# Windowed attention and a top-2 mixture of experts: each weight slice gathered in two halves, second products six units behind first ones

**Profile.** How to read it: one execution, slowest core, us unless ns; L and a number is a source line. 1 busy time by engine, 2 the same in 40 slices (tenths; PEclk the granted TensorE clock), 3 DMA queues, 4 the chain that set the end, 5 groups by cost and what they waited for, 6 DMA issues and landing times.

```text
span 1822.2 us, 44086 instructions; the slowest of 8 cores (1768.2 to 1822.2 us)
## 1 busy us (share of the span) xinstructions
PE 1573.5 (86%) x17561; PEld 1110.2 (61%) x17561; DVE 414.6 (23%) x837; ACT 643.5 (35%) x2028; POOL 442.2 (24%) x464
## 2 busy tenths in 40 slices
PE   3899999998299988997999998898897999999942
PEld 3466666664267666765776766676675676677600
DVE  0266767766500000000000000000000000000155
ACT  1365566564033322332332332232232233233245
POOL 2000000000333322332332332333232233332151
PEclk9899999997599999999999999999999999999955
DMA  9474111117801896299279599449969729910096
GB/s 156 65 129 89 43 48 48 37 37 124 151 18 29 136 177 133 58 173 185 53 137 187 135 175 173 99 84 185 175 111 184 150 54 173 224 40 15 36 300 253
DMA packets 78184, 217.53 MB, mean 119 GB/s; under 512 B 42730, under 2 KB 49754, under 8 KB 69794
## 3 DMA queue, kind: packets, MB, share of 16 engines
q0 software_dynamic: 65312, 173.16, 53.5%
q1 hardware_dynamic: 12674, 41.56, 6.0%
HBM read 1400.62 MB, written 33.03 MB: 787 GB/s over the span
## 4 chain that ended last, share of the span: by engine, by line
PE 61%; DMA 23%; issue 5%; DVE 5%; ACT 3%; DVEq 1%; another core or an unknown queue 1%; POOL 1%; ACTq 0%; POOLq 0%; SPq 0%
PE ps_h L402 24%; PE ps_y L413 23%; DMA Wsl<-we,widx 18%; PE ps_qk L276 6%; PE ps_sc L306 3%; DMA wqkv_b<-wqkv 3%; PE ps_pt L348 2%; DMA out<-outb 1%; DVE stats L460 1%; DVE probsT L466 1%; PE ps_qk L282 1%; ACT probs_u L759 1%; PE ps_av L323 1%; ACT fsq L795 1%
## 5 line engine op out<-in xcount | busy, mean ns | idle before, releaser
L402 PE MATMUL ps_h<-xT,Wsl 128*128 128x128 bf16 x9984 | 623.8, 222 | 82.0 <-DMA Wsl<-we,widx 76.0
L402 PEld LDWEIGHTS ps_h<-xT,Wsl 128*128 128x128 bf16 x9984 | 593.5, 99 | 155.5 <-issue 100.2
L786 ACT ACTIVATE hs<-ps_h,b1g 128x128 bf16<-128x128 f32 x1248 | 356.8, 368 | 860.3 <-PE ps_h L402 814.2
L413 PE MATMUL ps_y<-Wsl,hs 128*128 128x512 bf16 x2496 | 600.3, 384 | 1.0 <-ACT hs L786 0.5
L891 POOL DMA_INDIRECT Wsl<-we,widx x312 | 308.8, 990 | 824.3 <-PE ps_y L413 791.7
L413 PEld LDWEIGHTS ps_y<-Wsl,hs 128*128 128x128 bf16 x2496 | 234.0, 99 | 231.2 <-issue 16.8
L678 DVE COPY xT<-ps_h 128x1024 bf16<-128x1024 bf16 x39 | 27.0, 692 | 866.6 <-PE ps_h L391 866.6
L460 DVE TENSOR_REDUCE stats<-ps_sc 128x1 f32<-128x384 f32 x256 | 141.3, 556 | 181.1 <-PE ps_sc L310 80.2
L276 PE MATMUL ps_qk<-xT_S,wqkv_b 128*128 128x128 bf16 x2176 | 134.4, 221 | 28.9 <-DMA mask_b<-maskr 28.4
L759 ACT ACTIVATE probs_u<-ps_sc,stats 128x384 bf16<-128x384 f32 x256 | 147.4, 583 | 28.5 <-DVE stats L460 19.9
L276 PEld LDWEIGHTS ps_qk<-xT_S,wqkv_b 128*128 128x128 bf16 x2176 | 125.1, 99 | 29.0 <-issue 29.0
(11 more groups left out here) (128 smaller groups left out, 643.7 us busy)
## 6 DMA issues: line engine op xcount, KB each, us to landing
ys<-yo SPq DMA_DIRECT2D x39, 512.0 KB
Wsl<-we POOLq DMA_DIRECT2D x8, 2048.0 KB
xch<-xh SPq DMA_DIRECT2D x16, 512.0 KB, 3.3
out<-outb SPq DMA_DIRECT2D x16, 512.0 KB, 7.7
wqkv_b<-wqkv POOLq DMA_DIRECT2D x6, 1024.0 KB, 30.9
Wsl<-we,widx POOLq DMA_INDIRECT x312
xT_S<-xt POOLq DMA_DIRECT2D x18, 256.0 KB, 3.8
x<-x1r SPq DMA_DIRECT2D x16, 256.0 KB, 2.0
```

The lines of the kernel that those rows point to most:

```text
L402: mm = t.matmul(ps_h[TURN_U[n] % 2][:, c, :], Wsl[:, wsl(k), FS * dc + 128 * c:FS * dc + 128 * (c + 1)], xT[:, b % RXT, dc, :], start=(dc ...
L413: mm = t.matmul(ps_y[:, b % 3, 512 * dh:512 * (dh + 1)], hs[:, n % 3, c, :], Wsl[:, wsl(k), 8 * FS + D * c + 512 * dh:8 * FS + D * c + 512 ...
L786: a = s.activation(out=hs[:, n % 3, c, :], in_=ps_h[TURN_U[n] % 2][:, c, :], func=AF.Gelu, bias=b1g[:, b % RB1, 4 * k + c:4 * k + c + 1])
```

**Old kernel.**

| | before |
|---|---|
| time, median of 3 runs | 1839.45 us (1824.75 to 1845.22) |
| the profiled execution's own time | 1823.74 us |
| its span, slowest core | 1822.2 us |
| spans of the eight cores | 1768.2 to 1822.2 us |
| PE busy | 1573.5 us (86%) |
| POOL busy | 442.2 us (24%) |
| gathers of weights (L891) | 312, 308.8 us of POOL, 990 ns each |
| share of the chain that ended last: first products, second products, gathers of weights | 24%, 23%, 18% |

**Reference program.**

```python
x = L0_attn_x                                      # [2, 8192, 1024]
x = _layernorm(x + _L0_attn_ref(x, L0_attn_w_qkv)) # 16 heads, window 128, its two neighbours
# _L0_ffn_ref: 8 experts, d_ff 4096, top 2
gate_probs = jax.nn.softmax(jnp.einsum('bsd,de->bse', x, Wg) + bg)
topk_probs, topk_idx = jax.lax.top_k(gate_probs, 2)
topk_probs = topk_probs / jnp.sum(topk_probs, axis=-1, keepdims=True)
onehot = jax.nn.one_hot(topk_idx, 8, dtype=x.dtype)
weights = jnp.einsum('bske,bsk->bse', onehot, topk_probs)
h = jax.nn.gelu(jnp.einsum('bsd,edf->bsef', x, W1) + b1, approximate=False)
y = jnp.einsum('bsef,efd->bsed', h, W2) + b2
out = _layernorm(x + jnp.einsum('bsed,bse->bsd', y, weights))
```

**Modification.** The table of weights in DRAM has rows of half the length: for each slice, 128 rows of W1 and then 128 of W2. Each half of a slice has its own semaphore and its own gather, 624 instead of 312. The first product waits for W1 alone, the second for W2 alone. The gather of W1 is issued when the first product is done, that of W2 when the second is done. The second product of unit n - 6 is now run behind the first product of unit n, instead of that of unit n - 1; in a unit with a transpose, it runs between the transpose and the first product. `hs` has 8 buffers instead of 3, taken from a pad in SBUF.

```diff
+LD = 6
+RH = LD + 2
...
-    s_wld = [sem(f"s_wld{i}") for i in range(NSL)]
+    s_wld = [[sem(f"s_wld{i}_{j}") for j in range(2)] for i in range(NSL)]
...
-    hs = sb(stk_D, "hs", [128, 3, 4, TB], BF16)
+    hs = sb(stk_D, "hs", [128, RH, 4, TB], BF16)
...
         def up(n):
             b, k = UNITS[n]
-            t.wait_ge(s_wld[k], 16 * (b + 2))
+            t.wait_ge(s_wld[k][0], 16 * (b + 2))
...
         def down(n):
             b, k = UNITS[n]
+            t.wait_ge(s_wld[k][1], 16 * (b + 2))
             t.wait_ge(s_gel, n + 1)
...
-            up(n)
-            if n >= 1:
-                down(n - 1)
-        down(NUN - 1)
+
+            if n in FLIP_AT and n >= LD:
+                down(n - LD)
+                up(n)
+            else:
+                up(n)
+                if n >= LD:
+                    down(n - LD)
+        for n in range(NUN - LD, NUN):
+            down(n)
...
-            if n >= 3:
-                s.wait_ge(s_dn, n - 2)
+            if n >= RH:
+                s.wait_ge(s_dn, n - RH + 1)
...
-        def weights(b, s):
-            g.indirect_dma_start(out=Wsl[:, wsl(s), :], out_offset=None, in_=wed[:, :],
-                                 in_offset=bass.IndirectOffsetOnAxis(ap=widx[:, b, s:s + 1], axis=0),
-                                 bounds_check=last_w, oob_is_err=False).then_inc(s_wld[s], 16)
+        def weights(b, s, i):
+            g.indirect_dma_start(out=Wsl[:, wsl(s), 8 * FS * i:8 * FS * (i + 1)], out_offset=None, in_=wed[:, :],
+                                 in_offset=bass.IndirectOffsetOnAxis(ap=widx[:, b, 2 * s + i:2 * s + i + 1], axis=0),
+                                 bounds_check=last_w, oob_is_err=False).then_inc(s_wld[s][i], 16)
...
-        for n in range(NUN):
-            b, k = UNITS[n]
+        for n in range(NUN + LD):
+            b, k = UNITS[n] if n < NUN else (NB, 1)
...
             if b + 1 < NB:
-                g.wait_ge(s_dn, n + 1)
-                weights(b + 1, k)
+                g.wait_ge(s_u, n + 1)
+                weights(b + 1, k, 0)
+            if n >= LD:
+                b, k = UNITS[n - LD]
+                if b + 1 < NB:
+                    g.wait_ge(s_dn, n - LD + 1)
+                    weights(b + 1, k, 1)
```

More of the change, by code:

```diff
@@ L100, in build_nc @@
     b2d = nc.dram_tensor("b2", [NEXP, D], F32, kind="ExternalInput").ap()
-    wed = nc.dram_tensor("we", [NEXP * NSL * 128, 16 * FS], F32, kind="ExternalInput").ap()
+    wed = nc.dram_tensor("we", [NEXP * NSL * 2 * 128, 8 * FS], F32, kind="ExternalInput").ap()
     cstd = nc.dram_tensor("cst", [128, 256], F32, kind="ExternalInput").ap()
@@ L166, in build_nc @@
     ge = sb(P, "ge", [128, NCH], F32)
-    widx = sb(P, "widx", [128, NB, NSL], U32)
+    widx = sb(P, "widx", [128, NB, 2 * NSL], U32)
     xidx = sb(P, "xidx", [128, NB], U32)
@@ L177, in build_nc @@
     K_E, K_E8, K_W, K_B1, K_P = cst[:, 0:8], cst[:, 8:16], cst[:, 16:32], cst[:, 32:32 + NB], cst[:, 72:73]
-    K_SP, K_ONE, K_THR, K_I = cst[:, 80:88], cst[:, 88:96], cst[:, 96:112], cst[:, 128:256]
+    K_SP, K_ONE, K_THR, K_I = cst[:, 80:96], cst[:, 96:104], cst[:, 104:120], cst[:, 128:256]
     def stc(c):
@@ L226, in build_nc @@
     xT = sb(stk_D, "xT", [128, RXT, 8, TB], BF16)
-    hs = sb(stk_D, "hs", [128, 3, 4, TB], BF16)
+    hs = sb(stk_D, "hs", [128, RH, 4, TB], BF16)
     yo = sb(stk_D, "yo", [128, 2, D], F32)
-    sb(stk_D, "pad", [128, 1952], F32)
+    sb(stk_D, "pad", [128, 672], F32)
     stk_E = ExitStack()
@@ L412, in down @@
                 for c in range(4):
-                    mm = t.matmul(ps_y[:, b % 3, 512 * dh:512 * (dh + 1)], hs[:, n % 3, c, :],
+                    mm = t.matmul(ps_y[:, b % 3, 512 * dh:512 * (dh + 1)], hs[:, n % RH, c, :],
                                   Wsl[:, wsl(k), 8 * FS + D * c + 512 * dh:8 * FS + D * c + 512 * (dh + 1)],
@@ L638, in dve @@
         v.drain()
-        v.scalar_tensor_tensor(out=same, in0=eb, scalar=float(128 * NSL), in1=same, op0=ALU.mult, op1=ALU.add)
+        v.scalar_tensor_tensor(out=same, in0=eb, scalar=float(256 * NSL), in1=same, op0=ALU.mult, op1=ALU.add)
         v.drain()
-        v.tensor_tensor(out=g2, in0=same.unsqueeze(2).to_broadcast([128, NB, 8]),
-                        in1=K_SP.unsqueeze(1).to_broadcast([128, NB, 8]), op=ALU.add)
+        g3 = rb[:, 1:3, :].rearrange("p a b -> p (a b)")[:, 0:NB * 16].rearrange("p (b e) -> p b e", e=16)
+        v.tensor_tensor(out=g3, in0=same.unsqueeze(2).to_broadcast([128, NB, 16]),
+                        in1=K_SP.unsqueeze(1).to_broadcast([128, NB, 16]), op=ALU.add)
         v.drain()
-        v.tensor_copy(out=widx[:], in_=g2).then_inc(s_tab, 1)
+        v.tensor_copy(out=widx[:], in_=g3).then_inc(s_tab, 1)
         v.wait_ge(s_inv, 1)
@@ L684, in dve @@
                 flipped(FLIP_AT[n])
-            if n >= 1 and UNITS[n - 1][1] == NSL - 1:
-                yrows(UNITS[n - 1][0])
-        yrows(NB - 1)
+            if n >= LD and UNITS[n - LD][1] == NSL - 1:
+                yrows(UNITS[n - LD][0])
+        for n in range(NUN - LD, NUN):
+            if UNITS[n][1] == NSL - 1:
+                yrows(UNITS[n][0])
         for g in range(2):
@@ L782, in act @@
             s.wait_ge(s_u, n + 1)
-            if n >= 3:
-                s.wait_ge(s_dn, n - 2)
+            if n >= RH:
+                s.wait_ge(s_dn, n - RH + 1)
             for c in range(4):
-                a = s.activation(out=hs[:, n % 3, c, :], in_=ps_h[TURN_U[n] % 2][:, c, :], func=AF.Gelu,
+                a = s.activation(out=hs[:, n % RH, c, :], in_=ps_h[TURN_U[n] % 2][:, c, :], func=AF.Gelu,
                                  bias=b1g[:, b % RB1, 4 * k + c:4 * k + c + 1])
@@ L853, in w_part, with first @@
                         in_=wqkv[:, w0:w0 + 512].rearrange("(c p) f -> p c f", p=128)).then_inc(s_w[kind][half], 16)
+        def first(s):
+            for i in range(2):
+                g.dma_start(out=Wsl[:, wsl(s), 8 * FS * i:8 * FS * (i + 1)],
+                            in_=wed[128 * (2 * s + i):128 * (2 * s + i + 1), :]).then_inc(s_wld[s][i], 16)
         x_chunk(0)
@@ L876, in pool @@
                 e0_slice = c - 6
-                g.dma_start(out=Wsl[:, wsl(e0_slice), :],
-                            in_=wed[128 * e0_slice:128 * (e0_slice + 1), :]).then_inc(s_wld[e0_slice], 16)
-        last_x, last_w = g.to_reg(TPC - 1), g.to_reg(NEXP * NSL * 128 - 1)
+                first(e0_slice)
+        last_x, last_w = g.to_reg(TPC - 1), g.to_reg(NEXP * NSL * 2 * 128 - 1)
         last_b, last_y = g.to_reg(NEXP * 128 - 1), g.to_reg(NB * TB - 1)
@@ L883, in pool @@
         for s in range(3, 6):
-            g.dma_start(out=Wsl[:, wsl(s), :], in_=wed[128 * s:128 * (s + 1), :]).then_inc(s_wld[s], 16)
+            first(s)
         g.wait_ge(s_av, NPAIR)
@@ L906, in pool @@
         bias(0)
-        g.wait_ge(s_wld[0], 16)
-        weights(0, 0)
+        g.wait_ge(s_wld[0][0], 16)
+        weights(0, 0, 0)
         g.wait_ge(s_x1st, 16 * NCH)
@@ L913, in pool @@
         bias(1)
-        for s in range(1, NSL):
-            g.wait_ge(s_wld[s], 16)
-            weights(0, s)
-        for n in range(NUN):
-            b, k = UNITS[n]
+        for s in range(NSL):
+            for i in range(2):
+                if s or i:
+                    g.wait_ge(s_wld[s][i], 16)
+                    weights(0, s, i)
+        for n in range(NUN + LD):
+            b, k = UNITS[n] if n < NUN else (NB, 1)
             if k == 0 and b + 2 < NB:
@@ L959, in make_in_maps @@
     w2 = np.asarray(L0_ffn_W2, dtype=np.float32).reshape(NEXP, NSL, FS // 128, 128, D)
[L960 to L963, removed]
+    we = np.empty((NEXP, NSL, 2, 128, 8 * FS), np.float32)
+    we[:, :, 0] = w1.transpose(0, 3, 2, 1, 4).reshape(NEXP, NSL, 128, 8 * FS)
+    we[:, :, 1] = w2.transpose(0, 1, 3, 2, 4).reshape(NEXP, NSL, 128, 8 * FS)
+    we = we.reshape(NEXP * NSL * 2 * 128, 8 * FS)
     b1 = np.ascontiguousarray(np.asarray(L0_ffn_b1, dtype=np.float32).reshape(NEXP, DFF // 128, 128)
@@ L972, in make_in_maps @@
     cst[:, 72] = np.arange(128)
-    cst[:, 80:88] = np.arange(128)[:, None] + np.arange(0, 1024, 128)
-    cst[:, 88:96] = 1.0
-    cst[:, 96:112] = np.arange(0, TPC, TB)
+    cst[:, 80:96] = np.arange(128)[:, None] + np.arange(0, 2048, 128)
+    cst[:, 96:104] = 1.0
+    cst[:, 104:120] = np.arange(0, TPC, TB)
     cst[:, 128:256] = np.arange(-128, 0)
```

**Predicted.** TensorE was taken as the bound, 312 units of 3.51 us (1095 us), plus waits for gathered weights while DMA is full. Gain 76 + 39 - 20 = 95 us, so 1839 - 95 = 1744 us, range 1718 to 1790.

**Effect.** Change in run time: +1.7%.

| | before | after |
|---|---|---|
| time, median of 5 executions each | 1839.45 us (1824.75 to 1950.88) | 1884.94 us (1853.69 to 2057.48) |
| the profiled execution's own time | 1823.74 us | 1901.15 us |
| its spans, cores 0 to 3 | 1793.0 to 1822.2 us | 1815.2 to 1899.6 us |
| its spans, cores 4 to 7 | 1768.2 to 1798.6 us | 1743.5 to 1771.7 us |
| POOL busy, slowest core | 442.2 us | 755.4 us |

The kernel became slower: the ratio is 1.0172, with a 95% interval of 1.0094 to 1.0251. The ratios here leave out executions in which one die ran clearly slower than the other; the profiled one of after is such an execution, but the same split stands in the two that the ratio keeps (1853.69 and 1876.73 us: cores 0 to 3 took 1810.0 to 1875.2 us, cores 4 to 7 1745.2 to 1777.1 us).

What follows compares the result with a forecast made beforehand.

Steps and rivals of the forecast that it cites:

- The step that failed: GpSimd: 312 extra gathers cost about 1 us each, in a 3.51 us unit with room; nothing added to TensorE.
- The mechanism that was right: Weight gathers on DMA: an expert's 16.8 MB need about 113 us; the time for them grows from about 95 to 123 us.
- The term that was mis-sized: TensorE's waits for weights: 76 us of waits plus 39, less 20 for experts with few blocks, a gain of 95 us.
- the whole 123 us: Time for one expert's gathers after the change: some 21 + 8 + 6 units, against about 113 us needed.
- 148: DMA rate left for weights, in GB/s: 176 GB/s at share 0.99, against 28 GB/s between experts.
- 18 us late of the 26 allowed: Gather queue: falls behind about 2.5 us per slice, ending some 18 us late of 26, so nearly all waits go.
- The rival that was named: Cores slow each other at memory or half-length gathers move slower; waits stay, about 1850 us; slower by over 1%: 0.03.

Runs made afterwards that it cites:

- both with added gathers: Kernel before plus 304 gathers that move nothing, of 128 rows in one run (1899.47 us, ratio 1.0222) and 16 rows in the other (1892.99 us, ratio 1.0295).

**Why the prediction was wrong.**

The prediction was 1744 us, faster with a chance of 0.90. The kernel took 1884.94 us, and the ratio was 1.017 (1.009 to 1.025), slower.

**The main cause.** Cutting each gather in two doubled the number of gathers that GpSimd issues, from 312 to 624, of which 512 move nothing because the expert stays the same. On the four cores of one die this held TensorE up: single matmuls of a group started 0.2 to 4.0 us late, with no wait of the program between them (the hold-up). In the changed kernel that idle time is 56.7 to 121.7 us on cores 0 to 3 (2.6 to 8.4 us before) and nothing on cores 4 to 7. Two runs from either side show it. With all of the change kept and only gathers left out that move nothing on any core (352 instead of 624), the kernel took 1792.57 us, a ratio to before of 0.974 (0.965 to 0.983). With the kernel before left as it was and 304 gathers added that move nothing, it took 1899.47 us, a ratio of 1.022 (1.011 to 1.034), with 48.4 to 64.5 us of the same idle on four cores. The idle is the evidence of this second run and not its time: 304 plain transfers of 16 KB cost the kernel before as much (ratios 1.025 from GpSimd, 1.018 from SyncE), and there it went mostly into longer waits for weights.

The hold-up has a place. In the changed kernel, from 530 us of the span on, 75 to 99% of it on each of the four cores ended 2 to 8 us after the start of a gather of tokens, which comes once in eight units and stands with the bias and the weights in a run of up to six gathers back to back; before, that run had three or four. The change doubled the gathers everywhere, but it paid for them there. On the slowest core, core 1, the idle of this kind grew by 113.3 us and the waits for weights before first products (48.9 us) went; TensorE's busy time for the same work grew by 45.7 us, with a mean granted clock of 0.932 instead of 0.942. That core's span grew by 106.6 us.

**The step that failed.** "The 312 extra gathers cost GpSimd about 1 us each, in a unit of 3.51 us where it has room; nothing is added to TensorE." The first half holds for GpSimd's busy time (617.4 us for 624 gathers). The second half leaves out that GpSimd's gathers can cost TensorE time though no instruction is added to it, and it is this that was false: it put at nothing what measured 56.7 to 121.7 us on four cores. Room on GpSimd was also missing once: for block 0 it issues 15 gathers in a row, 1.30 us apart, before the one for block 1. These are core 4 after, GpSimd, and then TensorE:

```profile
489.07 1.00 POOL L908 DMA_INDIRECT Wsl<-we,widx  x1 [0.30 <-issue]
...
507.19 0.99 POOL L908 DMA_INDIRECT Wsl<-we,widx  x1 [0.30 <-issue]
...
511.10 1.00 POOL L908 DMA_INDIRECT Wsl<-we,widx  x1 [0.30 <-issue]
```

```profile
513.54 7.04 PE L405 MATMUL ps_h<-xT,Wsl 128*128 128x128 bf16 x96 [11.97 <-DMA Wsl<-we,widx]
```

The gather issued at 511.10 us is the one that TensorE's fourth first product waits for, 11.97 us. The halves bring most of this wait (7.3 to 9.1 us with the halves alone); the lag adds to it, as TensorE runs its first six first products without a second product between them.

**The mechanism that was right.** The demand on the DMA engines did fall. Where no hold-up covers it, the wait for weights went from 41.0 to 62.7 us (cores 4 to 7 before) to 29.4 to 42.9 us, 11.5 to 12.3 us of which is the wait just told; these cores gained 12.0 to 37.7 us of span. With the halves alone and no lag, the four cores that were not held up took 1771.5 to 1783.6 us; with the change and fewer gathers, the same four took 1758.0 to 1782.9 us; the kernel before took 1802.2 to 1849.8 us on them. Most of the gain therefore seems to come with the halves, and less with the lag; no run has the lag without the halves.

**The term that was mis-sized.** The gain was put at 95 us, with nearly all waits gone. It was read from core 3, which waited most (76.0 us; the other seven 41.0 to 64.4 us). And the sum compared an expert's bytes with the whole 123 us in which its halves come free and are wanted, though for the first six units only W1 comes free, one half in three units. After that two halves come free in three units: by an estimate from the prediction's own terms 2.1 MB in 10.5 us, 199 GB/s, where it reckoned with 148. The queue was taken to end 18 us late of the 26 allowed, as if it were full from the first half on. Windows of core 7 after, with the DMA share and GB/s last:

```profile
580.00:600.00 20.00, 20.00 (x236) 14.93 (x235) 0.69 (x1) 6.26 (x23) 12.90 (x13) 1.00 0.25 42
600.00:620.00 20.00, 20.00 (x233) 14.78 (x232) 1.92 (x2) 6.36 (x23) 11.05 (x12) 1.00 0.71 131
620.00:640.00 20.00, 20.00 (x225) 14.33 (x223) 1.92 (x2) 5.75 (x20) 12.72 (x13) 1.00 1.03 186
...
680.00:700.00 20.00, 14.34 (x163) 10.25 (x160) 1.92 (x2) 4.59 (x16) 10.37 (x11) 1.00 1.02 154
```

The engines stand partly idle until 620 us, are full from there to 700 us, and the waits come at the end, now before second products (timeline of TensorE on core 7 after):

```profile
687.99 1.89 PE L417 MATMUL ps_y<-Wsl,hs 128*128 128x512 bf16 x8 [3.00 <-DMA Wsl<-we,widx]
700.91 3.29 PE L417 MATMUL ps_y<-Wsl,hs 128*128 128x512 bf16 x8 [3.56 <-DMA Wsl<-we,widx]
```

With fewer gathers the kernel gained about 2.6% (0.974), some 48 us of 1848: half of the 95.

**The rival that was named.** It said that the cores slow each other at the memory or that half-length gathers are slow, so that the waits stay, 1850 us. The time went that way, but not for that reason: the waits for weights fell, and the bytes moved at 186 GB/s with a full DMA share, as before (176 GB/s at a share of 0.99).

**What stays open.** By what path a gather delays TensorE, and why on one die only, no run shows. 304 plain transfers from SyncE, with 16 semaphore increments and 144 small packets each, went with 3.0 to 10.7 us of idle, which speaks against the increments and the packets; but they ran on another chip than the added gathers did. It is open too whether the gather of tokens counts or the length of the run in which it stands, and no run spreads these gathers out. With 352 gathers the profiled execution still had 62.0 and 79.5 us of idle on two cores, and was the longest of its four. The trace itself is short on the held-up cores: in the changed kernel's trace

```
records of semaphore events in the trace
cores 0 to 3: 10115  9781 10690 10233
cores 4 to 7: 16939 16879 16979 16986
```

so cores 0 to 3 lack about 6,200 to 7,200 of some 17,000 records, nearly all of them records of landed transfers. The core that lacks most idles most: the four have 112.8, 121.7, 56.7 and 87.6 us of idle, and the order is the same in the run with the halves alone and in both with added gathers. So the hold-up may have to do with the recording. The Trainium skill, in "NOTIFIC — the notification-queue block", section "Overflow: three behaviours, one of which stalls the engine", says that the block that writes such records pushes back on their producers rather than lose one inside, and that a full ring outside it drops new records or, in another mode, stalls the producer. The missing records agree with dropping; that TensorE is pushed back on no run here shows, and since every execution was recorded, none tells what the kernel does unrecorded. The run with 304 plain transfers from SyncE speaks for caution: its cores 0 to 3 lack records too (13261 to 13903 against 16183 to 16848) and idled 3.0 to 10.7 us.

**What to carry to other kernels.**

Count what a split adds in commands, not only in bytes: an indirect gather that moves nothing is not free, and 312 more gathers cost this kernel more than a better overlap gave. Look at where they pile up: here nearly all of the pauses came at one place in every eight units, where six stood in a row. Look at every core, not at the slowest alone: here four became faster and four slower, and one die's cores told the gain and the other's the price. When a "busy" engine pauses inside a group of instructions that has no wait, look at what the other engines issue at that moment.

**What the runs showed that was not expected.**

- TensorE can pause inside a group of matmuls while no data that the program waits for are missing: up to 4.0 us between two matmuls of one group, on four cores of one die, with GpSimd's gathers 1.26 us apart beside it. The Trainium skill, in "Runtime: NRT & Kernel Launch", section "Instruction fetch mechanics", says that instructions are streamed in 16 KiB blocks and that the cost of a block's boundary is mostly hidden. The trace agrees on the blocks (145 instruction packets, 2.38 MB before: 16.4 KB each), but the pauses fall between single instructions, five of them within 6 us on core 1 of the changed kernel (885.6 to 891.2 us), and not one for each block.
- A skipped gather leaves packets: those under 512 bytes rose from 42,730 to 80,618 with 312 more gathers of weights, 256 of which move nothing (about 144 for each of these).
- 304 plain transfers of 16 KB in the kernel before, 5 MB beside 217 MB, cost 1.8 to 2.5%. The waits for weights stood at 84.3 to 107.0 us on cores 0 to 3 (48.9 to 76.0 us in the earlier trace of before).
